# Four layers over a graph: own products read back in the relation stage, a residual norm one block later, a shorter root

**Trace summary.** The page is one execution under the profiler, slowest core; times in us unless marked ns, Lnnn a source line. Parts: engine busy times, 40 slices in busy tenths (PEclk is TensorE's granted clock), DMA queues, the critical chain, the costliest instruction groups (busy, mean ns, idle before and its releaser), DMA issues.

```text
span 3342.1 us, 42848 instructions
## 1 busy us (share of the span) xinstructions
PE 2121.1 (63%) x14275; PEld 1836.6 (55%) x14276; DVE 2169.4 (65%) x5824; ACT 1245.1 (37%) x1339; POOL 1816.3 (54%) x1791
## 2 busy tenths in 40 slices
PE   2875999999999456666456666643333344554455
PEld 1554999999999344444344444423333333544444
DVE  7997776766768466767567888863433335555555
ACT  1886766676675333333223333310000003222222
POOL 2333222222222577777477777727777767777771
PEclk7987999999999667777677788766666666666667
DMA  2100000000000644444345555422222224444441
GB/s 64 25 1 1 0 0 0 0 0 0 0 0 2 195 131 139 141 139 135 97 136 149 150 153 151 136 66 52 59 59 58 59 57 125 133 132 136 133 121 36
DMA packets 133729, 264.99 MB, mean 79 GB/s; under 512 B 33994, under 2 KB 77622, under 8 KB 133510
## 3 DMA queue, kind: packets, MB, share of 16 engines
q0 software_dynamic: 72208, 188.45, 20.9%
q1 hardware_dynamic: 24678, 50.78, 4.8%
q10 hardware_dynamic: 36692, 23.93, 2.3%
HBM read 235.41 MB, written 27.85 MB: 79 GB/s over the span
## 4 chain that ended last, share of the span: by engine, by line
POOL 33%; DVE 13%; issue 12%; PE 8%; DMA 1%; ACT 1%; ACTq 0%; POOLq 0%; DVEq 0%
POOL t_rows L2200 12%; POOL t_rows L2621 11%; POOL t_rows L2955 10%; DVE t_rows L2400 3%; PE t_sum_ps L2308 2%; DVE t_own L1988 2%; DVE t_onehot L2127 1%; PE t_product_ps L1934 1%; PE t_sum_ps L2642 1%; PE t_sum_ps L3015 1%; DMA t_rows<-rel_table_b,t_rel 0%; DMA t_rows<-kv_table_b,t_src 0%; PE t_small_ps L2994 0%; DVE t_so_far L2371 0%; DVE y_fast L2420 0%
## 5 line engine op out<-in xcount | busy, mean ns | idle before, releaser
L2200 POOL DMA_INDIRECT t_rows<-gat_table,t_src x806 | 770.2, 956 | 327.3 <-issue 242.5
L1238 PE MATMUL hop_ps<-parts,wide 128*128 128x256 f32 x5900 | 713.9, 284 | 4.1 <-DVE parts L1334 2.8
L1238 PEld LDWEIGHTS hop_ps<-parts,wide 128*128 128x128 f32 x5900 | 711.2, 192 | 6.1 <-issue 3.6
L1289 ACT CAST wide<-counts 128x3200 fp32r<-128x3200 fp8e4 x177 | 506.3, 2863 | 230.9 <-PE hop_ps L1238 211.4
L2308 PE MATMUL t_sum_ps<-t_rows,t_onehot 128*128 128x264 f32 x1660 | 466.1, 449 | 101.6 <-DVE t_rows L2400 101.6
L1299 POOL CAST wide<-counts 128x3200 fp32r<-128x3200 fp8e4 x59 | 168.7, 2859 | 580.7 <-PE hop_ps L1238 564.7
L2621 POOL DMA_INDIRECT t_rows<-rel_table_b,t_rel x403 | 385.0, 955 | 181.4 <-issue 179.9
L2308 PEld LDWEIGHTS t_sum_ps<-t_rows,t_onehot 128*128 128x128 f32 x1660 | 370.2, 227 | 181.3 <-issue 104.7
L2955 POOL DMA_INDIRECT t_rows<-kv_table_b,t_src x403 | 384.1, 953 | 137.0 <-issue 121.2
L2642 PE MATMUL t_sum_ps<-t_rows,t_onehot 128*128 128x128 f32 x830 | 151.2, 366 | 291.6 <-DMA t_rows<-rel_table_b,t_rel 291.6
L2642 PEld LDWEIGHTS t_sum_ps<-t_rows,t_onehot 128*128 128x128 f32 x830 | 147.0, 279 | 300.6 <-issue 297.9
(11 more groups left out here) (452 smaller groups left out, 3318.7 us busy)
## 6 DMA issues: line engine op xcount, KB each, us to landing
t_dst_wide<-dst_row SPq DMA_DIRECT2D x72, 544.0 KB, 4.1
t_rows<-gat_table,t_src POOLq DMA_INDIRECT x806
rel_table_b<-t_stage ACTq DMA_DIRECT2D x25, 512.0 KB, 3.4
t_rows<-rel_table_b,t_rel POOLq DMA_INDIRECT x403, 2.5
t_rows<-kv_table_b,t_src POOLq DMA_INDIRECT x403
gat_table<-t_own ACTq DMA_DIRECT2D x10, 520.0 KB, 4.3
kv_table_b<-t_fresh ACTq DMA_DIRECT2D x5, 512.0 KB, 2.9
out<-x SPq DMA_DIRECT2D x6, 256.0 KB
```

Source lines behind the costliest of these rows:

```text
L1238: last = nc.tensor.matmul(ps[bank][0:columns.shape[-1], 0:2 * D], columns[:, k, :], parts[old][:, k, :], start=(k == 0), stop=(k == NB - 1))
L1289: nc.scalar.copy(wide[b % B][:, :, :], column(b)).then_inc(widened, 1)
L2200: c.nc.gpsimd.indirect_dma_start(t.rows[:, slot(k), 0:FW], None, self.table, bass.IndirectOffsetOnAxis(ap=t.src[:, k:k + 1], axis=0)).then ...
```

**Old kernel.**

| what | us |
|---|---|
| median of 3 runs | 3344.31 |
| the profiled execution | 3343.69 |
| its span | 3342.1 |
| layer 1, 1107 to 1652 | 545 |
| layer 2 to the last store of its products, 1652 to 2241 | 589 |
| relation stage, 2241 to 2763 | 522 |
| stage after it and finish, 2763 to 3342 | 579 |

**Computes.**

```
x = _layernorm(x + _L0_gnn_ref(x, deg_isqrt[:, None], src, dst), axis=-1)   # 10 hops of propagation
x = _layernorm(x + _L1_gnn_ref(x, edge_index, ...), axis=-1)                # two attention layers, then @ Wo + bo
x = _layernorm(x + _L2_gnn_ref(x, edge_index, edge_type_8, edge_weight, L2_gnn_W, L2_gnn_W0, 3125), axis=-1)
x = _layernorm(x + _L3_gnn_ref(x, src, dst, ...), axis=-1)                  # dot attention, feed forward
```

**Change tried.** There are four parts.

- **Mix.** All 25 blocks are mixed in the relation stage. For blocks 0 to 17 the products are read back from `rel_table_b`: SyncE (SP) issues one DMA of 512 KB a block into two buffers that lie behind the ring in `t_rows`, and waits for the mix two blocks earlier. The ring of the relation stage shrinks from four blocks to three for that. ACT no longer waits for a mix before it overwrites a stage buffer.
- **One block later.** For sets 0 to 3 `after.dve` moves from the block in which the set is done to the end of the next one, in both layers, and the entries of `LATE` move one block later too. Sets 4, 5 and 6 stay.
- **Gain and shift** of the hidden norm leave DVE. They become `scale` and `bias` of ACT's relu on the turned state, where a feature is a partition.
- **Shorter root.** The first guess takes one instruction for two, and the halving and the product are one instruction for two: two fewer in each `inverse_root`.

The core of the diff:

```
-    v.tensor_scalar(scaled, var, 0.5, None, ALU.mult)
-    then(v.tensor_scalar(tmp.bitcast(i32), var.bitcast(i32), 1, None, ALU.arith_shift_right))
-    then(v.tensor_scalar(root.bitcast(i32), tmp.bitcast(i32), -1.0, float(0x5F3759DF) - 2.0 ** 31, ALU.mult, ALU.add))
-    then(v.tensor_tensor(scaled, scaled, root, ALU.mult))
+    then(v.tensor_scalar(root.bitcast(i32), var.bitcast(i32), -0.5, float(0x5F3759DF) - 2.0 ** 31, ALU.mult, ALU.add))
+    then(v.scalar_tensor_tensor(scaled, var, 0.5, root, ALU.mult, ALU.mult))
...
-        c.nc.scalar.activation(t.turned_x[:, i % 2, 0:m], t.pt[0:HID, 0:m], ACT.Relu).then_inc(self.copied, 1)
+        c.nc.scalar.activation(t.turned_x[:, i % 2, 0:m], t.pt[0:HID, 0:m], ACT.Relu, bias=t.gains[:, layer.number, 1:2], scale=t.gains[:, layer.number, 0:1]).then_inc(self.copied, 1)
...
+    def sp(self, sp, layer):
+        sp.wait_ge(layer.summed, sums_through(NB - 2))
+        for b in range(NB - STAGES):
+            sp.wait_ge(self.tabled[b % STAGES], 16 * (b // STAGES + 1))
+            if b >= 2:
+                sp.wait_ge(self.mixed, b - 1)
+            sp.dma_start(self.back[:, b % 2, :].rearrange("p (r f) -> p r f", r=NREL), self.node_rows[b * P:(b + 1) * P, :, :]).then_inc(self.read_back[b % 2], 16)
...
-                act.wait_ge(self.mixed, b - STAGES + 1)
...
-        total = t.own[:, b, 0:D]
+        total, products = t.own[:, b, 0:D], t.stage[:, b % STAGES, :]
+        if b < NB - STAGES:
+            dve.wait_ge(self.read_back[b % 2], 16 * (b // 2 + 1))
+            products = self.back[:, b % 2, :]
...
+DEFERRED = 4
-        LATE.setdefault(min(_blocks[-1] + 2 + _lo // 2, NB) if ...
+        LATE.setdefault(min(_blocks[-1] + 2 + (_i < DEFERRED) + _lo // 2, NB) if ...
...
-            then(norm_set(c, then, t.norm, blocks, lambda b: t.hidden[:, b, 0:HID]))
-            then(v.tensor_tensor(at, at, gain, ALU.mult))
-            v.tensor_tensor(at, at, shift, ALU.add).then_inc(self.normed, 1)
+            norm_set(c, then, t.norm, blocks, lambda b: t.hidden[:, b, 0:HID]).then_inc(self.normed, 1)
...
-            if b - 1 in SET_DONE:
+            if b - 1 in SET_DONE and SET_DONE[b - 1] >= DEFERRED:
                 self.after.dve(dve, self, SET_DONE[b - 1])
+            if b - 2 in SET_DONE and SET_DONE[b - 2] < DEFERRED:
+                self.after.dve(dve, self, SET_DONE[b - 2])
...
-            for _, blocks in LATE.get(b - 1, []):
-                self.after.dve_mix(dve, blocks)
...
-REL_RING = 4
+REL_RING = 3
...
-            if b < NB - MIXED_EARLY:
-                self.before.mix(dve, MIXED_EARLY + b)
+            self.before.mix(dve, b)
...
                 second.sp(sp, enter.row, first)
+                leave.sp(sp, second)
                 cross.sp(sp, enter.row, second)
```

More of the change, by code:

```diff
@@ L1729, in sp_late @@
             sp.dma_start(tile, ap).then_inc(self.weights, 16)
-        pairs = [(t.params[:, i, j, :], spread(d[f"L1_gnn_{m}{n}"], HID)) for i, n in enumerate("12") for j, m in enumerate(("b", "g", "be"))]
+        pairs = [(t.params[:, i, :], spread(d[f"L1_gnn_b{n}"], HID)) for i, n in enumerate("12")]
+        pairs += [(t.gains[:, i, j:j + 1], d[f"L1_gnn_{m}{n}"].rearrange("(p o) -> p o", o=1)) for i, n in enumerate("12") for j, m in enumerate(("g", "be"))]
         pairs += [(t.wo[:, :], d["L1_gnn_Wo"]), (t.bo[:, :], spread(d["L1_gnn_bo"], D))]
@@ L1862, in act @@
             act.wait_ge(self.done, SETS[i - 2][-1] + 1)
-        c.nc.scalar.activation(t.turned_x[0:HID, i % 2, 0:m], t.pt[0:HID, 0:m], ACT.Relu).then_inc(self.copied, 1)
+        c.nc.scalar.activation(t.turned_x[0:HID, i % 2, 0:m], t.pt[0:HID, 0:m], ACT.Relu, bias=t.gains[:, layer.number, 1:2], scale=t.gains[:, layer.number, 0:1]).then_inc(self.copied, 1)
         for b in blocks:
@@ L1882, in dve_last @@
     def dve_last(self, dve):
-        pass
-    def dve_mix(self, dve, blocks):
         pass
@@ L1906, in __init__ @@
         self.mixed, self.mix_step = c.sem("into_rel_mixed"), c.sem("into_rel_mix_step")
+        self.read_back = [c.sem(f"into_rel_read_back{q}") for q in range(2)]
+        at = REL_RING * CAP * D
+        self.back = t.rows[:, :, :].rearrange("p s f -> p (s f)")[:, at:at + 2 * NREL * D].rearrange("p (s f) -> p s f", s=2)
+        self.node_rows = table.rearrange("(r n) f -> n r f", r=NREL)
+    def sp(self, sp, layer):
[5 more added lines that the diff above has]
+            sp.dma_start(self.back[:, b % 2, :].rearrange("p (r f) -> p r f", r=NREL), self.node_rows[b * P:(b + 1) * P, :, :]).then_inc(self.read_back[b % 2], 16)
     def pe(self, pe, layer, i):
@@ L1985, in mix @@
         then = chained(dve, self.mix_step, b * NREL)
-        total = t.own[:, b, 0:D]
+        total, products = t.own[:, b, 0:D], t.stage[:, b % STAGES, :]
+        if b < NB - STAGES:
+            dve.wait_ge(self.read_back[b % 2], 16 * (b // 2 + 1))
+            products = self.back[:, b % 2, :]
         for r in range(NREL):
-            last = v.scalar_tensor_tensor(total, t.stage[:, b % STAGES, r * D:(r + 1) * D], t.own_rel[:, r, b:b + 1], total, ALU.mult, ALU.add)
+            last = v.scalar_tensor_tensor(total, products[:, r * D:(r + 1) * D], t.own_rel[:, r, b:b + 1], total, ALU.mult, ALU.add)
             then(last)
         dve.nop().then_inc(self.mixed, 1)
[L1992 to L1996, removed]
     def own_products_out(self):
@@ L2420, in close @@
             then(v.tensor_reduce(hid, own.rearrange("p (h f) -> p f h", h=HEADS), AX, ALU.add))
-            then(v.scalar_tensor_tensor(hid, hid, 1.0 / HEADS, t.params[:, self.number, 0, :], ALU.mult, ALU.add))
+            then(v.scalar_tensor_tensor(hid, hid, 1.0 / HEADS, t.params[:, self.number, :], ALU.mult, ALU.add))
         def norm(i):
             blocks = SETS[i]
-            at = t.hidden[:, blocks[0]:blocks[-1] + 1, 0:HID]
-            gain, shift = (t.params[:, self.number, j, :].rearrange("p (o f) -> p o f", o=1).to_broadcast([P, len(blocks), HID]) for j in (1, 2))
-            then(norm_set(c, then, t.norm, blocks, lambda b: t.hidden[:, b, 0:HID]))
-            then(v.tensor_tensor(at, at, gain, ALU.mult))
-            v.tensor_tensor(at, at, shift, ALU.add).then_inc(self.normed, 1)
+            norm_set(c, then, t.norm, blocks, lambda b: t.hidden[:, b, 0:HID]).then_inc(self.normed, 1)
         make_hots(0)
@@ L2617, in pool @@
                     pool.wait_ge(self.summed, groups_through(k - REL_RING * CAP))
-                if b >= REL_RING and k == (b + 1) * CAP - 1 and shared(b):
+                if b >= REL_RING and k == (b + 1) * CAP - 1 and shared(b - REL_RING):
                     pool.wait_ge(self.summed, groups_through((b + 1 - REL_RING) * CAP))
```

8 lines of the change are left out of this document (3 added, 5 removed).

**Predicted.** Layer 2 was bounded by POOL's gathers (82.5 us a set), its waits for PE's sums and the gatherless tail. Gains of 3.2 + 21.8 + 7.5 + 0.3 + 0.3 + 1.1 = 34.2 us off 3343.69 gave 3309.5, range 3303 to 3321.

**Outcome.** The kernel now needs 1.1% less time.

The changed kernel took 3308.05 us (median of 4 runs, 3306.08 to 3309.3), beside 3343.9 for the kernel before (4 runs, 3342.74 to 3345.42). The ratio is 0.9892, with a 95% interval of 0.9875 to 0.9909. That is 35.9 us less. The forecast was 3309.5, in a range of 3303 to 3321.

A forecast was written before the change was run, and what follows sets the result against it.

The forecast's parts named there:

- Ring waits, 21.8 us: Layer 2: of POOL's five waits for PE's sums, 25.3 us, four go and set 4's stays at 3.5.
- The moved wait, first rival: Layer 2: products ahead of block 10's sums make POOL wait there, 4 to 16 us lost; chance 0.14.
- The margin: Layer 2, sets 0 to 3: block 10's first sums at 57.0, POOL wants them at 58.5, 1.5 us left.
- The tail, 7.5 + 0.3: End of layer 2: mixes 6.3, two roots 0.6, gain and shift 0.6 go; last residual norm's root gives 0.3.
- Relation stage, nothing lost: Relation stage: takes 144 mixes (57 us) and 18 reads under DVE's 306 us idle, staying at 522 us.
- second and third rival: Relation stage: gathers slowed or a late read, 8 us lost, chance 0.09; or reads pace it, 63 lost, slower, 0.03.
- The Trainium skill's rule: Relation stage: shared port lock makes gathers wait half a mix, 8 us lost; left out of the sum.
- the hold that the prediction put at 0: Relation stage: a mix delaying a gather beside it, 0.12 us per group of sixteen, at most 1.1; taken as 0.
- End of layer 1: Layer 1 from block 20 on: gain and shift of three norms plus three roots, 3.2 us gained.
- The shorter root: 0.3 us a root where nothing covers it: finish 1.1 in all, relation stage's last 0.3, others in layer terms.
- Relu with scale and bias: ACT's relu taking over gain and shift: 0.05 us more each, 0.3 at most on the chain; taken as 0.

The follow-up runs named there:

- e3: The kernel before with the shorter root alone put in; 3332.34 us, ratio 0.9965.
- e1: The changed kernel with DEFERRED = 0, so residual norms and product pairs stand where they were before; 3315.58 us, ratio 0.9917.
- e2: The changed kernel with the mixes of blocks 0 to 17 back in layer 2, no reads, a ring of four; 3322.11 us, ratio 0.9936.
- e6: The changed kernel with every read-back of the relation stage issued twice, one behind the other, the mix waiting for both; 3307.91 us, ratio 0.9893.
- e7: The changed kernel with the four old instructions ahead of each root's Newton loop again; 3314.25 us, ratio 0.9908.
- e5: The changed kernel with set 4 deferred too and both its product pairs ahead of block 22's sums; 3311.19 us, ratio 0.99.

**Why the prediction was right.**

**Ring waits, 21.8 us: right.** 25.3 became 3.46. The root alone takes 5.0 of them (e3). Both other halves count: e1 has the waits without the deferral (11.4 in sum), e2 without the mixes' removal (9.9). With the root in place, layer 2 is 581.7 us (e3); without the mixes 566.9 (e1), with the deferral alone 571.6 (e2), with both 558.7. So from e3 the mixes' removal alone gives 14.8, the deferral alone 10.1, and the two together 23.0, some 2 less than their sum (gain and shift moved too in all but e3).

**The moved wait, first rival: excluded.** The margin was 3.5 us, not 1.5. PE was 0.8 earlier and POOL 1.2 later than worked out, so both terms erred to the safe side. The margin held, and that it was wider than worked out is luck.

**The tail, 7.5 + 0.3: right.** The stretch without a gather shrank by 8.4.

**Relation stage, nothing lost: nearly right.** For the reads, e6 excludes the second and third rival more firmly than the result could: with 36 of them the stage took 520.9 us. DVE's wait for PE shrank by 42, where I said 57. The moved mixes are 50.7 us busy (the 57 counted the gaps between them too), and DVE's waits for ACT in the same stage (L2570 before, L2569 after) shrank by another 10.8, from 19.8 to 9.0. The mixes cost a little at POOL, by the next point.

**The Trainium skill's rule** ("SBUF — State Buffer", section "SBUF: two separate sides"), by which a mix could hold a gather up, was given 8 us. 144 mixes came to this stage and the gathers' mean went from 955 to 952 ns, but the mean hides a small hold. After, the 188 gathers of the stage that have no DVE instruction beside them take 943 ns in the mean, none over 0.95 us. The 77 beside a mix take 962, and nine of them over 1 us, such as this one; eight of the nine begin 0.11 to 0.13 us behind the start of a mix instruction:

```profile
2345.72 1.06 POOL L2620 DMA_INDIRECT t_rows<-rel_table_b,t_rel  x1 [0.30 <-issue]
```

In all ten profiles no gather of this stage without DVE work beside it passes 0.96 us (2022 of them), and the means beside a mix are 957 to 981. Of the gathers that begin 0.09 to 0.15 us behind the start of a mix instruction 58 of 69 pass 1 us, and of those that begin at another point of one 2 of 349. So the hold that the prediction put at 0, with a bound of 1.1, is there: 77 x 18 ns, 1.4 us, an estimate. The 8 us of the rule are excluded. The stage took 519.7 and 520.0 us in e2 and e3, with the mixes of blocks 0 to 17 elsewhere, and 520.7 to 522.2 in the six with them and the new root.

**Mis-sized terms**, each small and partly against one another:
- *End of layer 1*, forecast 3.2, measured 1.2. I counted three norms from block 20 on as the chain. In the chain after, POOL's gathers lead up to 1583.39, where block 22's rows land, so block 20's norm (0.94 and a root) is covered:

```profile
1582.15 0.94 POOL t_rows L2203
1583.09 0.30 issue
1583.39 2.74 DMA t_rows<-gat_table,t_src
...
1587.17 0.55 DVE t_so_far L2374
```

- *The shorter root.* 0.27 us each was right (a finish root: 3292.37 to 3293.07 in e7, 3289.18 to 3289.60 after, so 0.28). Where it counts was not: the handover at the end of the propagation, 1.5 us, was not in the sum. e3's 5.0 us of ring waits are more than the 3.0 that two roots a set give; four sets there average 87.1 us for 88.2 before. Why is open.
- *Relu with scale and bias*, priced 0 with a bound of 0.05, takes 0.18 us more, for a set of four as for two. The Trainium skill has that price ("ScalarE: Activation LUTs", section "What ACT_TABLE_LOAD costs"): each operand that is one value per partition adds some 93 ns to an ACTIVATE, two of them 0.19. The trace agrees, and looked up beforehand it would have been the better bound.
- *Run-to-run parts.* The last hop's matmuls ended between 1079.0 and 1082.6 us in the profiles, whatever the root, and the relation stage had 519.7 to 522.9 us, nearly all of it in the gathers' own mean length (950 to 957 ns, 403 of them). Between the profiles of before and after that is 1.2 and 1.3 us in favour of the prediction's sign, which no step of it had. So that the time came within 1.5 us of the forecast is in part luck: a layer 1 put 2.0 too high, a handover put at nothing and these parts offset one another.

**What to carry to other kernels.**

Where an engine of fixed pace (here POOL at 1.25 us a gather) sets a whole stretch, work on the others is worth only what brings them below its pace: compute that pace first, then ask which block of a set is above it. Two remedies for one lag can overlap (here by some 2 of 25 us), so price them together, and expect the lag to appear at the one place where neither works. A wait that vanishes is a gain only if it stands on the chain: e5 cleared the wait at block 23 and was slower, because what moved stood ahead of the sums that the end of the layer needed. And a mean over a whole stage can hide a hold: compare the instructions with company to those without.

**What the runs showed of the hardware.**

ScalarE's relu from PSUM with a per-partition scale and bias from SBUF takes longer than the plain one: 728 ns in the mean of seven (layer 2, after) for 544 (before).

A DVE instruction can be held by a POOL one. In the last hop of the propagation POOL runs a cast of 128 x 3200, and one DVE instruction beside it takes 2.15 us for its 0.35 and ends 0.13 after the cast (timeline of both engines, after):

```profile
1064.32 0.35 DVE L1356 SCALAR_TENSOR_TENSOR x<-cut_first,c_h,x 128x128 f32<-128x128 f32 x1
...
1064.96 2.86 POOL L1299 CAST wide<-counts 128x3200 fp32r<-128x3200 fp8e4 x1 [9.14 <-PE hop_ps L1238]
1065.03 0.35 DVE L1354 SCALAR_TENSOR_TENSOR cut_first<-hop_ps,c_sum,cut_first 128x128 f32<-128x128 f32 x1
...
1065.80 2.15 DVE L1356 SCALAR_TENSOR_TENSOR x<-cut_first,c_h,x 128x128 f32<-128x128 f32 x1
```

L1354 beside the same cast, with one input in PSUM, isn't held; L1356 has its inputs in SBUF. This fits the lock that the Trainium skill's section describes, on real work of POOL, and it recurs with each of the last five casts, every 12.0 us. L1352, with one tensor from SBUF, is held too where it falls beside a cast (2.92 us for 0.29, in e7's lines).

The same form of instruction in the mix, beside the issue of gathers, is not held: 352 ns in the mean, with a gather beside it or without. The gather is, by some 0.1 us in 9 of 77 cases, or 18 ns in the mean; 78 gathers beside one-hots (L2654) take 965 ns, eleven of them over 1 us. By the rule as I had used it, each would have waited for half a mix.
